# Order of the first loads and of the first K and V products in a linear-attention kernel, and ScalarE's queue for the rows of mean and 1/std

**Profiler page.** How to read it: one execution, slowest core, us unless ns; L and a number is a source line. 1 busy time by engine, 2 the same in 40 slices (tenths; PEclk the granted TensorE clock), 3 DMA queues, 4 the chain that set the end, 5 groups by cost and what they waited for, 6 DMA issues and landing times.

```text
span 1605.5 us, 27878 instructions; the slowest of 8 cores (1595.2 to 1605.5 us)
## 1 busy us (share of the span) xinstructions
PE 1532.8 (95%) x8304; PEld 695.9 (43%) x8304; DVE 798.0 (50%) x1389; ACT 947.2 (59%) x1721; POOL 63.7 (4%) x82
## 2 busy tenths in 40 slices
PE   4867999999999999998999999999999999999998
PEld 2433555555555555542344444444444444444333
DVE  4454766666666665254443444344434443444332
ACT  4424555555555555546766666666666666666671
POOL 2000000000000000000000000000000000000000
PEclk9888999999999999998999999999999999999999
DMA  9938544444444444225031333133313331332121
GB/s 174 261 94 185 158 145 145 146 145 145 145 145 145 145 145 145 52 55 157 14 118 54 112 112 118 54 111 112 119 53 112 112 118 54 112 112 92 53 93 66
DMA packets 71837, 186.05 MB, mean 116 GB/s; under 512 B 8432, under 2 KB 16624, under 8 KB 69904
## 3 DMA queue, kind: packets, MB, share of 16 engines
q1 hardware_dynamic: 43408, 108.09, 21.3%
q0 software_dynamic: 28288, 76.19, 17.4%
HBM read 142.95 MB, written 50.39 MB: 120 GB/s over the span
## 4 chain that ended last, share of the span: by engine, by line
PE 89%; DMA 3%; DVE 3%; ACT 2%; issue 2%; SPq 0%; ACTq 0%; DVEq 0%
PE ps L541 14%; PE ps L546 14%; PE ps L410 13%; PE ps L455 13%; PE ps L403 12%; PE ps L377 7%; PE ps L517 6%; PE ps L504 4%; PE ps L355 4%; DMA rows_scratch<-rr 2%; ACT kp L881 1%; DMA xtok<-x_rows 1%; ACT rb L891 1%; DVE stat L579 1%; DVE stat L663 1%
## 5 line engine op out<-in xcount | busy, mean ns | idle before, releaser
L819 ACT ACTIVATE kp<-ps 128x512 bf16<-128x512 f32 x512 | 271.4, 598 | 210.6 <-PE ps L355 210.5
L760 DVE TENSOR_TENSOR vaug<-ps,rb 64x512 bf16<-64x512 f32 x256 | 175.8, 687 | 274.0 <-ACT rb L896 273.3
L410 PE MATMUL ps<-W,xn 128*128 128x512 bf16 x1024 | 264.8, 384 | 16.8 <-DVE vaug L629 16.8
L891 ACT ACTIVATE rb<-ps 64x512 f32<-64x512 f32 x256 | 151.2, 591 | 216.2 <-PE ps L517 215.5
L881 ACT ACTIVATE kp<-ps 128x512 bf16<-128x512 f32 x512 | 264.4, 604 | 13.0 <-PE ps L504 9.9
L403 PE MATMUL ps<-xn,W 128*128 128x512 bf16 x1024 | 263.6, 383 | 0.4 <-DVE xn L680 0.4
L546 PE MATMUL ps<-vaug,W 128*128 128x512 bf16 x1024 | 262.4, 380 | 0.0
L377 PE MATMUL ps<-kp,vaug 128*128 128x256 bf16 x1024 | 199.6, 278 | 8.7 <-DVE ctxacc L644 8.7
L517 PE MATMUL ps<-kp,xtok 128*128 128x512 bf16 x512 | 193.5, 380 | 12.6 <-DVE vaug L760 12.6
L896 ACT ACTIVATE rb<-rb 64x512 f32<-64x512 f32 x256 | 160.9, 628 | 39.4 <-ACT rb L891 3.0
L783 DVE SCALAR_TENSOR_TENSOR ctxacc<-ps,bsum_sb,xb 128x512 f32<-128x512 f32 x128 | 96.2, 751 | 150.7 <-PE ps L546 150.7
(11 more groups left out here) (60 smaller groups left out, 994.7 us busy)
## 6 DMA issues: line engine op xcount, KB each, us to landing
xb<-xT POOLq DMA_DIRECT2D x16, 2048.0 KB, 14.6
outT<-ctxacc SPq DMA_DIRECT2D x128, 256.0 KB, 2.0
xtok<-x_rows SPq DMA_DIRECT2D x14, 2048.0 KB, 12.9
xb<-xT SPq DMA_DIRECT2D x28, 1024.0 KB, 18.5
xn_scratch<-xn POOLq DMA_DIRECT2D x32, 512.0 KB, 6.0
xn<-xn_scratch POOLq DMA_DIRECT2D x8, 1024.0 KB, 10.4
vaug<-xn_scratch POOLq DMA_DIRECT2D x8, 1024.0 KB, 9.8
rb<-rows_scratch SPq DMA_DIRECT2D x14, 512.0 KB, 6.4
```

Source lines behind the costliest of these rows:

```text
L410: mm = pe.matmul(A[g % 2][:], xnb[s % 2][:, dc, 128 * tc:128 * (tc + 1)], W2[:, dc, 512 * vh:512 * (vh + 1)], start=(dc == 0), stop=(dc == 7))
L760: ve.tensor_mul(yT[t % 2][sl, h // 2, :], NUM[H % 2][sl, :], rb[sl, 2 + (H // 2) % 2, :]).then_inc(v_y, 1)
L819: ac.activation(kp[n % 8][:], KF[n % 4][:], AF.Exp).then_inc(a_kp, 1)
L891: ac.activation(rb[o:o + 64, (H // 2) % 2, :], NUM[H % 2][64 - o:128 - o, :], AF.Ln, bias=1e-6).then_inc(a_ln, 1)
```

**Timings so far.**

| what | before |
|---|---|
| time, median of 3 runs (range) | 1602.6 us (1601.52 to 1606.31) |
| profiled execution: time / span of its slowest core | 1607.0 / 1605.5 us |
| spans of the eight cores | 1595.2 to 1605.5 us |
| TensorE matmuls busy | 1532.8 us, 95% |
| ScalarE (ACT) busy | 947.2 us, 59% |
| VectorE (DVE) busy | 798.0 us, 50% |

**Task.**

```python
xn = (x - mean) / sqrt(var + 1e-5)                    # over the 1024 features
q, k, v = xn @ Wq + bq, xn @ Wk + bk, xn @ Wv + bv    # 16 heads of 64
q_prime, k_prime = exp(q @ wq_feat), exp(k @ wk_feat) # 256 features a head
k_sum = k_prime.sum(over tokens)
context = k_prime^T @ v                               # head by head, over all tokens
D_inv = 1 / (q_prime @ k_sum + 1e-6)
att = (q_prime @ context * D_inv) @ Wproj + bproj
ffn = xn @ W.T + b + (xn @ V_r) @ C.T
out = x + att + ffn
```

**Modification.** The rows of tiles 0 and 1 are loaded first; the blocks of Wk and Wv follow with no wait on tile 1's rows. K of tiles 0 and 1 is made in an order by blocks of Wk, then V of tile 0, then a period (s = 1) with V of tile 1 and the features and context of tile 0. ScalarE's queue sends rr to DRAM and back, and ScalarE itself waits for the landing between the two. Statistics of tiles 2, 3 and 4 and the apply of tiles 2, 3 and 4 have new places. `first_stats` and `first_norm` take one group of 128 tokens instead of looping over four; `kv_matmuls` takes a range of matmuls instead of a half.

```diff
+FIRST_K = [(0, 0), (0, 1), (1, 0), (1, 1), (0, 2), (1, 2), (0, 3), (1, 3)]
+def first_k(q):
+    t, b = FIRST_K[q // 2]
+    return t, 2 * b + q % 2
...
             first_rows(0)
             sp.dma_start(cstf[:], d_cstf).then_inc(cf_in, 16)
-            sp.wait_ge(wk_in[2], 16)
             first_rows(1)
             sp.wait_ge(wv_in[2], 16)
             token_rows(2)
             sp.wait_ge(a_px, 4)
             x_tile(2)
...
-                sp.wait_ge(v_rr, t - 1)
-                sp.dma_start(d_rows[t].rearrange("k (p j) -> p k j", p=128),
-                             rr[t % 2][:]).then_inc(row_out[t % 2], 16)
-                sp.wait_ge(row_out[t % 2], 16 * (t // 2))
-                if t >= 4:
+            for t in range(3, NT):
+                sp.wait_ge(v_st, t - 2)
+                token_rows(t)
+                if t == 3:
+                    sp.wait_ge(a_px, 8)
+                else:
                     sp.wait_ge(v_xn, xn_count(t - 2, 7))
-                sp.dma_start(rb[:, 2 * (t % 2):2 * (t % 2) + 2, :],
-                             d_rows[t:t + 1, :, :].to_broadcast([128, 2, T])).then_inc(
-                    rb_in[t % 2], 16)
-                if t > 2:
-                    next_loads(t)
+                x_tile(t)
             for i in range(2):
...
-            gp.wait_ge(xr_in[0][1], 16)
+            gp.wait_ge(xr_in[0][3], 16)
             for b in range(4):
                 load_block(W1, d_wk, b, wk_in[b])
             gp.dma_start(bvb[:], d_bv.to_broadcast([128, D])).then_inc(bv_in, 16)
-            gp.wait_ge(xr_in[1][1], 16)
...
-                pe.wait_ge(a_kt, P + 1)
+                pe.wait_ge(a_kt, 16 if P < 16 else P + 1)
...
+            def kv_matmuls(s, g, dc0, dc1):
+                if dc0 == 0:
+                    if g <= 1 and s >= 2:
+                        pe.wait_ge(v_va, 8 * s - 1 + g)
+                    elif 2 <= g <= 9 and s >= 2:
                         pe.wait_ge(a_kt, 8 * s + g - 1)
+                    elif g in (8, 9) and s == 0:
+                        pe.wait_ge(a_kt, 7 + g)
+                    elif g in (8, 9) and s == 1:
+                        pe.wait_ge(v_va, g - 1)
...
-            for s in range(NT):
+            for q in range(16):
+                if q == 4:
+                    first_transposes(1)
+                if q >= 2:
+                    pe.wait_ge(a_kt, q - 1)
+                kv_matmuls(*first_k(q), 0, 8)
+            for g in range(8, 16):
+                kv_matmuls(0, g, 0, 8)
+            for s in range(1, NT):
                 for i in range(32):
                     n = 32 * (s - 1) + i
-                    if s == 0 and i == 16:
-                        first_transposes(1)
                     if s == 1 and i == 0:
                         pe.wait_ge(cb_in, 16)
-                    if s >= 1 and i % 4 == 0:
+                    if i % 4 == 0:
                         k_features(n // 4)
-                    kv_matmuls(s, i // 2, i % 2)
+                    if s == 1:
+                        kv_matmuls(1, 8 + i // 4, 2 * (i % 4), 2 * (i % 4) + 2)
+                    else:
+                        kv_matmuls(s, i // 2, 4 * (i % 2), 4 * (i % 2) + 4)
                     if n >= 4:
                         context(n)
...
+            def first_mean(t, j):
+                ve.wait_ge(a_pr, 4 * t + j + 1)
+                ve.scalar_tensor_tensor(rr[t][:, 1, j:j + 1], mv[:, j, 0:1], -1.0,
+                                        rr[t][:, 0, j:j + 1], ALU.mult,
+                                        ALU.mult).then_inc(v_pm, 1)
...
-            first_stats(0)
-            first_xn(0)
+            for t in range(2):
+                for j in range(4):
+                    first_stats(t, j)
+                    if t == 1 and j == 0:
+                        first_xn(0)
+                    if j >= 1:
+                        first_mean(t, j - 1)
+                first_mean(t, 3)
+            first_xn(1)
             ones(1)
             ve.wait_ge(cf_in, 16)
             ve.tensor_add(bsum_sb[:], cstf[:, 16:24], cstf[:, 24:32]).then_inc(v_bs, 1)
-            first_stats(1)
-            first_xn(1)
             for g in range(8):
                 v_out(0, g)
+                for k in {5: (0, 1, 2), 6: (3, 4, 5), 7: (6, 7)}.get(g, ()):
+                    stats(2, k)
+            moments(2)
             for s in range(1, NT):
-                a0 = 12 if s == 1 else 6 if s == 2 else 0
+                a0 = {1: 14, 2: 14, 3: 8}.get(s, 0)
                 for i in range(32):
+                    if s == 1 and i == 1:
+                        mean_row(2)
+                    if s == 2 and i == 0:
+                        for k in range(8):
+                            stats(3, k)
+                        moments(3)
+                    if s == 2 and i == 5:
+                        mean_row(3)
+                    if s == 3 and i == 0:
+                        mean_row(4)
                     if i % 2 == 0 and a0 <= i < a0 + 16 and s + 1 < NT:
                         apply(s + 1, (i - a0) // 2)
-                    if s == 1:
-                        if i == 0:
-                            for k in range(8):
-                                stats(2, k)
-                            moments(2)
-                        if i == 4:
-                            mean_row(2)
-                        if 15 <= i < 31 and i % 2 == 1:
-                            stats(3, (i - 15) // 2)
-                        if i == 30:
-                            moments(3)
-                    else:
-                        if 8 <= i < 24 and i % 2 == 1 and s + 2 < NT:
-                            stats(s + 2, (i - 8) // 2)
-                        if i == 24 and s + 2 < NT:
-                            moments(s + 2)
-                        if i == 26 and s + 2 < NT:
-                            mean_row(s + 2)
+                    b0 = 15 if s == 2 else 7
+                    if s >= 2 and b0 <= i < b0 + 16 and i % 2 == 1 and s + 2 < NT:
+                        stats(s + 2, (i - b0) // 2)
+                    if s >= 2 and i == b0 + 15 and s + 2 < NT:
+                        moments(s + 2)
+                    if s >= 3 and i == 24 and s + 2 < NT:
+                        mean_row(s + 2)
                     n = 32 * (s - 1) + i
                     if n % 4 == 3 and n >= 7:
                         context_out((n - 7) // 4)
-                    if i >= 17 and i % 2 == 1:
+                    if s == 1:
+                        if i % 4 == 3:
+                            v_out(1, i // 4)
+                    elif i >= 17 and i % 2 == 1:
                         v_out(s, (i - 17) // 2)
-                if s == 1:
-                    mean_row(3)
...
+            def rows_to_dram(t):
+                ac.wait_ge(v_rr, t - 1)
+                ac.dma_start(d_rows[t].rearrange("k (p j) -> p k j", p=128),
+                             rr[t % 2][:]).then_inc(row_out[t % 2], 16)
+            def rows_to_all(t):
+                ac.wait_ge(row_out[t % 2], 16 * (t // 2))
+                if t >= 4:
+                    ac.wait_ge(v_xn, xn_count(t - 2, 7))
+                ac.dma_start(rb[:, 2 * (t % 2):2 * (t % 2) + 2, :],
+                             d_rows[t:t + 1, :, :].to_broadcast([128, 2, T])).then_inc(
+                    rb_in[t % 2], 16)
...
-            first_norm(0)
-            for oc in range(NC):
-                k_out(0, oc)
-            first_norm(1)
+            for j in range(4):
+                first_norm(0, j)
+            first_xn(0)
+            first_norm(1, 0)
+            first_norm(1, 1)
+            k_out(*first_k(0), 0)
+            first_norm(1, 2)
+            k_out(*first_k(1), 1)
+            first_norm(1, 3)
+            k_out(*first_k(2), 2)
+            k_out(*first_k(3), 3)
+            first_xn(1)
+            for q in range(4, 16):
+                k_out(*first_k(q), q)
+            late = {1: (2, 1, 3, 7), 2: (3, 4, 6, 9)}
             for s in range(1, NT):
                 for i in range(32):
                     k_exp(32 * (s - 1) + i)
-                    if i < 16 and i % 2 == 1:
-                        k_out(s, i // 2)
-                    if s == 1:
-                        if i == 3:
-                            inv_std(2)
-                        if i == 31:
-                            inv_std(3)
-                    elif i == 25 and s + 2 < NT:
-                        inv_std(s + 2)
+                    if s >= 2 and i < 16 and i % 2 == 1:
+                        k_out(s, i // 2, 8 * s + i // 2)
+                    t, at_std, at_dram, at_all = late.get(s, (s + 2, 23, 25, 28))
+                    if t < NT:
+                        if i == at_std:
+                            inv_std(t)
+                        if i == at_dram:
+                            rows_to_dram(t)
+                        if i == at_all:
+                            rows_to_all(t)
+                    if s == 2 and i == 31:
```

(71 more changed lines are left out.)

**Outcome.** Slower: a run takes 2.9% more time than it did.

The changed kernel is slower. In the runs taken side by side it takes 1650.74 us (median of 4), the kernel before 1602.06 us (median of 4); ratio 1.0286, interval 1.0254 to 1.0317. The profiled execution took 1646.61 us, span 1645.1 us on its slowest core, 39.6 us over the one before; its cores lie between 1623.1 and 1645.1 us.

The account below looks back on a forecast made before the run. It took the cost to lie between the first K product and stage 3, later stages being bound by TensorE. A gain of 34 us there, less 3 for ScalarE, made net 31 off 1602.6: 1572 us, range 1561 to 1588.

Parts of the forecast that it names:

- The first K product starts at 24 us, and V of tile 0 ends at 70.7: Kernel start: first K product some 3 us later, at 24; two K products 30 us, transposes about 2, V 14.7.
- The period with V of tile 1 takes 26 us and stage 2 39.8, with 5 us of stalls in all; stage 3 starts at 141.5: Before stage 3: start at 136.5 without stalls, about 141.5 with 5 us for stalls and lower clock; gain 34 us.
- Early statistics and a queue apart from the tile loads should hide most of the store's time: Stages 1 and 2: tile 2's early statistics and a separate queue hide most, not all, of the mean and 1/std store.
- its 11.78 us behind the tile loads of SyncE's own queue: Kernel before, ahead of stage 3: store of mean and 1/std took 17.64 and 11.78 us behind SyncE's tile loads.
- Later stages are bound by TensorE as before, less 3 us for ScalarE: From stage 3 on: TensorE-bound as before; 3 us taken off the gain for ScalarE standing at the store.
- The strongest way to the other side: ScalarE waits itself for the store, which may land late (1631 us): All tiles: ScalarE's wait costs 62 us against the 34 gained, about 1631 us; chance of slower 0.03.
- Its price for a steady tile, 2.3 us: Rival's term: each of 14 tiles holds TensorE 2.3 us longer, the first two 15 us more each.
- the 3.7 us left for it: Steady stage: ScalarE has three steps of 1.24 us, 3.7 us, for the store to land.

**Why the prediction was wrong.**

I forecast 1572 us, a gain of 31; the kernel takes 1650.7, a loss of 48.7. A stage is the work of TensorE on one tile in the first phase, 39.8 us where nothing stalls. The rows of a tile, its mean and 1/std, are stored to DRAM (4 KB) and fetched to all partitions (512 KB). Step by step:

- *The first K product starts at 24 us, and V of tile 0 ends at 70.7.* Right: 23.1 us on the profiled core, and the period with V of tile 1 starts at 69.0 (median of cores). Removing the gap of 12.7 us between the K and V products of tile 0 worked as thought.
- *The period with V of tile 1 takes 26 us and stage 2 39.8, with 5 us of stalls in all; stage 3 starts at 141.5.* This step failed first. They took 40.8 and 61.6 us, and stage 3 starts at 171.4 against 172.8 before. The store of the rows was in the chain with 14.79 and 16.71 us, where it had 17.64 and 11.78 before: it was not hidden at all. Its time, and not 5 us, is the main term that was missing. The 26 us were too low as well: with the rows' transfers ahead of the tile loads, that period still took 30.2 to 30.3 us.
- *Early statistics and a queue apart from the tile loads should hide most of the store's time.* This is the thought behind both failures. A queue apart isn't a DMA engine apart. With ScalarE still sending the rows but the next tile's loads held back until the store had landed, it landed in 2.3 us; with the loads issued just ahead it took 7.1 us, up to 16.7. The Trainium skill's "DMA: Bandwidth & Descriptors", section "Issuing engines are not separate DMA queues", says that transfers started by ScalarE, SyncE or GpSimd run on the same 16 DMA engines and interleave. The traces agree: a 4 KB store on ScalarE's queue took 14 us beside 4 MB on SyncE's, and one on SyncE's took 11.5 us beside Wq's load on GpSimd's. I had also misread the second store of the kernel before: I put its 11.78 us behind the tile loads of SyncE's own queue, but those had landed by 90 us. What ran beside it was Wq's load, from GpSimd (core 1; it landed at 140.6 us):

```profile
116.94 0.95 POOL L278 DMA_DIRECT2D W<-wq  x1
```

  So the kernel before already held a store that a busy queue of another engine had made late.
- *Later stages are bound by TensorE as before, less 3 us for ScalarE.* This failed as badly: 34.0 us were lost from stage 3 on (median of cores). I read the diff as moving the rows to another queue, and missed what it took from SyncE's program. There "store the rows, wait, fetch them, then load the next tile" had held the 4 MB back until the store had landed and the fetch was issued, from tile 3 on. In the new program the loads follow the end of the statistics directly, which is just ahead of the rows of the same statistics; so the rows of every tile but the last met them.
- *The strongest way to the other side: ScalarE waits itself for the store, which may land late (1631 us).* The right mechanism, at a chance of 3% for any loss. Its price for a steady tile, 2.3 us, rested on a median of 6.0 us that mixes stores and fetches. Before, the store alone had (issue line of the store, slowest core):

```profile
DMA to landing us min/median/max: 2.1/3.1/17.6
```

  By that row a steady store would have fitted into the 3.7 us left for it. It didn't, because the change itself made it late (7.1 us). And ScalarE's standing is only one way in which a late landing costs. With the fetch handed to GpSimd, so that ScalarE waited for no store, the kernel still took 1648.5 us, since VectorE stood at the apply and held the evictions behind it; in that run the fetch was slower too, so it doesn't price the two ways apart.

The main cause of the measured outcome is the order of the transfers: the 4 KB store and the 512 KB fetch are issued after the next tile's 4 MB and run beside it. With SyncE made to wait for the fetch before it loads, and nothing else altered, the kernel takes 1602.6 us, 0.2% under the kernel before in the same session, where the changed kernel was 2.9% over it (1650.7); with the rows back on SyncE ahead of the loads, 1600.2. The rows' part put alone into the kernel before makes that 4.3% slower.

The rest of the forecast gain is missing even then. With the rows ahead of the loads the start gives 16.5 us by the start of stage 3 (156.3 against 172.8), and stage 3, 50.6 us long, takes 10.8 of them back. Of the 17.0 us by which stage 2 exceeded 39.8, some 8 were Wq's load beside the store of tile 3's rows: moved later, stage 2 took 48.5 us and the kernel 1590.7, 1.1% under the kernel before. What is left, some 4 us in the period with V of tile 1, 8.7 in stage 2 and 10.2 in stage 3, was not taken away by any run. In that kernel VectorE stands in both stages at statistics whose rows aren't there (core 4, 100 to 180 us):

```profile
125.52 0.69 DVE L594 BATCH_NORM_STATS2 stat<-xtok 128x6 f32<-128x512 f32 x1 [6.09 <-DMA xtok<-x_rows]
167.17 0.69 DVE L594 BATCH_NORM_STATS2 stat<-xtok 128x6 f32<-128x512 f32 x1 [14.34 <-DMA xtok<-x_rows]
```

The rows of tiles 4 and 5 can be loaded into the one buffer only when the statistics of the tile before are done, and their statistics were put at steps 15 and 7 of stages 2 and 3, sooner than 2 MB arrive. The two loads are also in the chain of waits, with 14.64 and 15.62 us. That this is what holds the two stages is argued from these waits, not shown.

**What to carry to other kernels.**

When an instruction stream is taken apart, list the orders that it enforced between transfers, not only the waits that it contained: a blocking wait ahead of a bulk load may be what keeps a small urgent transfer fast. A small transfer on a critical path should be issued, and better landed, ahead of bulk traffic on any queue; another queue doesn't shield it. To find out what a late transfer costs, follow it to every engine that consumes it: when one waiting engine was freed here, the next one waited 100.6 us in place of 81.5, for a fetch that had become slower, and the kernel's time moved by less than its interval.

**What the runs showed of the hardware.**

A 4 KB store by 128 partitions lands in 1.5 to 2.8 us (medians on one core of each kernel, from 175 us on) when it is issued ahead of the tile loads. Behind them it took 6.3 to 16.7 us on core 4 of the changed kernel, from ScalarE's queue; from SyncE's queue it took 17.6 us behind tile loads and 11.8 beside Wq's load in the kernel before. In 108 to 120 us of the kernel with the rows on SyncE's queue and Wq's load at its place, the DMA engines carried (queue, kind: packets, MB, share of 16 engines):

```profile
q0 software_dynamic: 792, 1.62, 102.8%
q1 hardware_dynamic: 272, 0.00, 3.7%
```

The store's queue moved 272 packets with next to no bytes, 17 for each of the 16 engines if they share alike, and the store needed 11.5 us, though the packets fill only 3.7% of the time. Without Wq's load the same store needed 1.5 us. From 108 to 113 us its queue q1 moved nothing; from 113 to 119 it moved all of it:

```profile
q1 hardware_dynamic: 272, 0.00, 7.3%
```

The store was issued at 108.44 us, and its first packet came only after 113: over 4 us passed before any of it ran. Then 17 packets an engine took 6 us, about 0.35 us each, an estimate from these rows. The Trainium skill's "DMA: Bandwidth & Descriptors", section "Queues, rings and completion order", says that each DMA engine goes round robin between its queue rows at packet granularity. The second stretch fits that, if every packet of the store waits for packets of the load; no run isolated it. It would mean that in traffic the number of its packets, not of its bytes, sets a part of a small scattered store's time. What held the first packet is open.
